# Two transformer layers on one core: first route stage inside the first attention block, and three smaller moves of work

**Profiler page.** How to read it: one execution, slowest core, us unless ns; L and a number is a source line. 1 busy time by engine, 2 the same in 40 slices (tenths; PEclk the granted TensorE clock), 3 DMA queues, 4 the chain that set the end, 5 groups by cost and what they waited for, 6 DMA issues and landing times. The chain is left out here.

```text
span 1240.8 us, 21244 instructions
## 1 busy us (share of the span) xinstructions
PE 1112.4 (90%) x5586; PEld 836.5 (67%) x5586; DVE 792.4 (64%) x2453; ACT 558.1 (45%) x1488; POOL 568.7 (46%) x550
## 2 busy tenths in 40 slices
PE   5759999999996999959999999997797999999980
PEld 5446667777785988836666777776465777888860
DVE  5768877656503666648888767624754675666648
ACT  2326676555601444437877666623112333444420
POOL 0656777565400666664444333202366443555530
PEclk9779999999997999989999999998897999999985
DMA  9622322222046666533333222102449943555556
GB/s 341 254 78 88 96 93 87 78 74 78 27 203 168 182 181 183 169 115 87 88 86 86 72 77 69 47 1 80 187 167 293 284 152 114 161 165 164 166 176 235
DMA packets 113407, 169.17 MB, mean 136 GB/s; under 512 B 16975, under 2 KB 82734, under 8 KB 112766
## 3 DMA queue, kind: packets, MB, share of 16 engines
q1 hardware_dynamic: 95822, 123.46, 33.5%
q0 software_dynamic: 15296, 42.26, 9.3%
q10 hardware_dynamic: 2176, 2.10, 0.5%
HBM read 103.96 MB, written 63.80 MB: 135 GB/s over the span
## 5 line engine op out<-in xcount | busy, mean ns | idle before, releaser
L1353 POOL DMA_INDIRECT yk_dram<-work,place x143 | 137.9, 964 | 174.4 <-ACT work L1445 73.1
L1385 PE MATMUL bank<-big_a,probsT 128*128 x760 | 200.3, 359 | 0.2 <-DVE probsT L1463 0.2
L989 PE MATMUL bank<-kT,qT 128*128 128x256 f32 (+3 forms) x512 | 170.2, 454 | 0.6 <-POOL qT L953 0.6
L1100 DVE TENSOR_REDUCE negmax<-bank 128x1 f32<-128x256 f32 (+3 forms) x256 | 116.1, 486 | 68.1 <-PE bank L991 66.7
L1189 ACT ACTIVATE probs<-bank,negmax 128x256 f32<-128x256 f32 (+3 forms) x256 | 133.3, 530 | 47.9 <-DVE negmax L1100 46.7
L934 POOL TENSOR_TENSOR parts<-wq,parts 128x256 fp32r<-128x256 f32 x64 | 48.9, 764 | 225.3 <-ACT parts L1180 225.3
L1023 PE MATMUL bank<-probsT,big_b 128*128 128x512 f32 (+3 forms) x512 | 148.5, 433 | 0.0
L1385 PEld LDWEIGHTS bank<-big_a,probsT 128*128 128x128 f32 x760 | 130.2, 194 | 21.6 <-issue 2.2
L1007 PE MATMUL bank<-const,probs 128*128 128x128 f32 x640 | 129.5, 276 | 12.1 <-issue 5.1
L973 PE MATMUL bank<-parts 128*128 128x512 f32 x256 | 116.6, 490 | 21.2 <-POOL parts L934 16.3
L1209 ACT ACTIVATE probsT<-bank,kh 128x512 f32<-128x512 f32 (+3 forms) x256 | 120.2, 526 | 28.4 <-PE bank L1007 25.3
(11 more groups left out here) (231 smaller groups left out, 2234.2 us busy)
## 6 DMA issues: line engine op xcount, KB each, us to landing
probs<-xs_dram SPq DMA_DIRECT2D x190, 132.0 KB, 2.4
work<-khT_dram SPq DMA_DIRECT2D x64, 256.0 KB, 3.3
xs_dram<-big_a SPq DMA_DIRECT2D x16, 792.0 KB, 11.1
wq<-in_wq SPq DMA_DIRECT2D x64, 128.0 KB, 2.3
big_a<-yk_dram SPq DMA_DIRECT2D x64, 128.0 KB, 2.1
big_a<-yk_dram SPq DMA_DIRECT2D x32, 256.0 KB, 6.5
big_a<-in_gu SPq DMA_DIRECT2D x1, 6144.0 KB, 18.3
stack_dram<-parts SPq DMA_DIRECT2D x24, 256.0 KB, 2.5
```

The costliest lines, as they stand in the source:

```text
L989: nc.tensor.matmul(s.ps[bank][:, at:at + w], s.qT[:, par, i * P:(i + 1) * P], s.kT[:, par, 0:w], start=True, stop=False)
L1100: v.tensor_reduce(s.negmax[:, par, i:i + 1], s.ps[bank][:, at:at + (i + 1) * P], AX.X, ALU.max, negate=True).then_inc(maxed, 1)
L1353: nc.gpsimd.indirect_dma_start(out=d["yk"], out_offset=bass.IndirectOffsetOnAxis(ap=s.place[:, i % PLACES:i % PLACES + 1], axis=0), in_=ou ...
L1385: mm = nc.tensor.matmul(s.ps[2 + i % 2][:, 0:W], rowsT[:, i % 2, k * P:(k + 1) * P], gu[:, k, bass.ds(e * W, W)], start=k == 0, stop=k == ...
```

**Old kernel.**

| | us |
|---|---|
| median of 3 runs (1241.28 to 1243.02) | 1242.52 |
| the profiled execution, its own time | 1242.63 |
| its span in the trace | 1240.8 |
| TensorE busy (PE) | 1112.4 (90%) |
| VectorE busy (DVE) | 792.4 (64%) |
| ScalarE busy (ACT) | 558.1 (45%) |
| GpSimd busy (POOL) | 568.7 (46%) |

**Reference program.**

```python
x = L0_attn_x
xn = _layernorm(x)
x = x + _L0_attn_ref(xn, ...) + _L0_ffn_ref(xn, ...)
xn = _layernorm(x)
x = x + _L1_attn_ref(xn, ...) + _L1_ffn_ref(xn, ...)

# _L0_attn_ref
q = (x @ Wq.T).reshape(b, n, H, D)
kv, kv_head, g = x @ Wkv.T, x @ Wkvh.T, x @ Wg.T
log_f_cumsum = jnp.cumsum(jnp.concatenate([zeros, jax.nn.log_sigmoid(g)], axis=1), axis=1)[:, :-1]
kv_head = jnp.cumsum(kv_head * jnp.exp(log_f_cumsum), axis=1)
k = jnp.einsum('bnd,bnh->bnhd', kv[..., :D], kv_head[..., :H])
v = jnp.einsum('bnd,bnh->bnhd', kv[..., D:], kv_head[..., H:])
scores = jnp.einsum('bnhd,bmhd->bhnm', rope(q), rope(k)) * scale    # causal, softmax, @ v, @ Wout

# _L0_ffn_ref
top_k_weights, top_k_indices = jax.lax.top_k(softmax(x @ gate), 4)
gate_up = jnp.einsum('TD,EDF->TEF', x, gate_up_proj)                # u * silu(g), @ down_proj, weighted sum
```

**Modification.** Route 0 is no block any more. Its parts are called from the attention block of batches 0 and 1 (`ahead`): the keys and the running sums ahead of the first query, and the choice of experts and slots in eight steps, one behind each of the units 0 to 7. The rope of the keys of batches 1 to 3 is spread over units 1 to 6 on GpSimd, and the scatters go to units 8 to 31. The experts' lag falls from 8 to 2 steps in the course of the block. In the second attention VectorE makes the first two low parts. In norm 1 VectorE does the sum of x. The aggregation of statistics follows each group of them.

```diff
+SCATTER_FROM, ROPE_KEY_FROM = 8, 1
+def route0(nc, s, d, sem, xs_zeroed):
...
+    def sync(sp):
+        sp.wait_ge(khT_ready, 4)
+        sp.dma_start(d["khT"], khT).then_inc(kh_out, 16)
+        sp.wait_ge(kh_out, 16)
+    def gpsimd(pool):
+        for step in range(4):
+            rope_key(pool, 0, step)
+    def gpsimd_in(pool, u, q_ready):
+        if ROPE_KEY_FROM <= u < ROPE_KEY_FROM + 2 * (BATCH - 1):
+            pool.wait_ge(q_ready, u + 1)
+            for step in range(2):
+                half = (u - ROPE_KEY_FROM) % 2
+                rope_key(pool, 1 + (u - ROPE_KEY_FROM) // 2, 2 * half + step)
+        if u == SCATTER_FROM:
+            pool.wait_ge(xs_zeroed, 16 * ZEROS)
+            pool.wait_ge(tagged, 1)
+            pool.wait_ge(slots_done, 1)
...
+    def scalar_keys(act):
+        a = nc.scalar.activation
+        key_out(act, 1)
+        act.wait_ge(summed, 1)
+        a(cum, te(SUMS[0][:, :]), ACT.Exp).then_inc(exp_ready, 1)
+        act.wait_ge(summed, 2)
+        a(s.kh[:], te(SUMS[1][:, :]), ACT.Copy).then_inc(kh_ready, 1)
...
+    def tensor_in(pe, u):
+        if u == 3:
+            pe.wait_ge(many_ready, 1)
+            for t in range(TILES):
+                mm = nc.tensor.matmul(COUNT[:, :], many[:, t, :], s.onesb[:], start=t == 0, stop=t == TILES - 1)
+            mm.then_inc(counted, 1)
...
+        def choose(u):
+            steps = (first_choices, lambda: choices(2), all_choices, tiles_of_experts, experts_of_tiles, tile_rows,
+                     ranks, slots)
+            if u < len(steps):
+                steps[u]()
...
@@ attention0, sync @@
+        if ahead:
+            for u in range(2):
+                sp.dma_start(s.wq[:, u], wq[:, u]).then_inc(w_in[u], 16)
+            ahead.sync(sp)
@@ attention0, gpsimd @@
-        split_low(0)
-        split_low(1)
+        if ahead:
+            ahead.gpsimd(pool)
+        if joined:
+            pool.wait_ge(wlow, 2)
+        else:
+            split_low(0)
+            split_low(1)
...
-            if not combining:
-                for k in (2 * (u % 2), 2 * (u % 2) + 1):
-                    scatter_tile(nc, s, d, 0, u // 2, gathered, (k,))
+            if ahead:
+                ahead.gpsimd_in(pool, u, q_ready)
+                per, first = NU - SCATTER_FROM, max(0, u - SCATTER_FROM)
+                for t, k in SCATTERS[len(SCATTERS) * first // per:
+                                     len(SCATTERS) * (first + (u >= SCATTER_FROM)) // per]:
+                    scatter_tile(nc, s, d, 0, t, gathered, (k,))
@@ attention0, tensor @@
+        if ahead:
+            ahead.tensor(pe)
         for u in range(2):
             query_waits(u)
...
+        if ahead:
+            pe.wait_ge(ahead.kp_out, BATCH)
...
             values(u - 1)
+            if ahead:
+                ahead.tensor_in(pe, u)
@@ attention0, vector @@
-        low_of_x(0)
+            for t in tiles:
+                dve.wait_ge(stat, t + 1)
+                v.bn_aggr(s.meanvar[:, t, :], s.stats[:, t, :]).then_inc(aggr, 1)
...
+        if ahead:
+            choose = ahead.vector(dve, lambda: low_of_x(0))
+        else:
+            low_of_x(0)
         if joined:
-            for j in range(len(joined.y_out)):
+            split_low(0)
+            split_low(1)
+            for j in range(4):
                 dve.wait_ge(joined.y_out[j], joined.landed[j])
         rotate(0)
...
             normalise(u)
+            if ahead:
+                choose(u)
@@ attention0, scalar @@
+        if ahead:
+            ahead.scalar_gains(act)
+            ahead.key_out(act, 0)
         high_of_x(0)
         split_high(0)
         split_high(1)
+        if ahead:
+            ahead.scalar_keys(act)
@@ expert @@
+    LAG_END, CATCH_UP = (2, 12) if layer == 0 else (2, 1)
+    def downs(i):
+        lag = max(LAG_END, LAG - max(0, i - LAG) // CATCH_UP)
+        return min(USED_TILES, max(0, i - lag + 1))
...
-            if i >= LAG:
-                down(i - LAG)
+            for n in range(downs(i - 1), downs(i)):
+                down(n)
@@ norm_block1 @@
-            for c in range(4):
-                pool.wait_ge(xn_ready, 4 * c + 4)
-                tiles = slice(4 * c, 4 * c + 4)
-                link(add(s.x[:, tiles], s.x[:, tiles], xn1[:, tiles], ALU.add))
...
+            for c in range(4):
+                tiles = slice(4 * c, 4 * c + 4)
+                link(v.tensor_tensor(s.x[:, tiles], s.x[:, tiles], xn1[:, tiles], ALU.add))
             dve.wait_ge(logits_done, 1)
```

More of the change, by code:

```diff
@@ L402, in route_block @@
     COUNT, ENDS, TILE_ROW = small[0:EXPERTS, 0:P], small[:, P:P + 2 * EXPERTS], small[:, 2 * P:2 * P + SLOT_TILES]
[L403 to L424, removed]
+    _, _, sg, su, sd = shared_weights(s)
+    xfT = s.big_b[:, 0:KC * TOKENS].rearrange("p (k n) -> p k n", k=KC)
+    silu, hid = s.probsT[:, 0:2 * SEQ].rearrange("p (a n) -> p a n", a=2), s.khb
+    rotate = attn1_view(s, "rotate").rearrange("p (a n) -> p a n", a=3)
+    wqs, wka, wkb, wv = (attn1_view(s, a).rearrange("p (k n) -> p k n", k=KC) for a in ("wqs", "wka", "wkb", "wv"))
+    bqs, bka, bkb, bv = (attn1_view(s, a) for a in ("bqs", "bka", "bkb", "bv"))
+    UP_BANK, V_BANK, Q_BANK, KA_BANK, KB_BANK, GATE_BANK = s.ps[2:8]
+    DOWN_BANKS = (RANK, small)
+    q_full, k_full = s.big_a[:, 0:SEQ], s.big_a[:, SEQ:2 * SEQ]
+    with signals(nc, "r1") as sem, ExitStack() as ctx:
         row_read = sem("row_read")
@@ L445, in route_block @@
-        block = ctx.enter_context(nc.Block())
[L447 to L477, removed]
+        joined = Buffers()
+        joined.moved, joined.stored, joined.projected, joined.taken = moved, stored, projected, taken
+        joined.x_added, joined.dropped, joined.early_in = x_added, dropped, early_in
+        attention = attention1(nc, s, d, lambda name: sem(f"{name}_c"), joined)
@@ new lines, in route_block, with _ @@
+        experts = expert(nc, s, d, 1, lambda name: sem(f"{name}_e1"), attention)
+        block = ctx.enter_context(nc.Block())
+        @block.sync
+        def _(sp):
+            gu, dn = d["gu1"].rearrange("(k p) n -> p k n", p=P), d["dn1"]
+            sp.dma_start(s.dn1[:, EARLY_DN1:], dn[:, EARLY_DN1:]).then_inc(early_in, 16)
+            sp.dma_start(s.gu1[:, 1, EARLY_GU1:], gu[:, 1, EARLY_GU1:]).then_inc(early_in, 16)
+            for b in range(BATCH):
+                q_hi, q_lo, k_hi, k_lo = (a.bitcast(F32) for a in parts1(s, b))
+                stack = d["stack1"][b]
+                sp.wait_ge(high_ready, 2 * b + 2)
+                sp.dma_start(stack[0, :, 0], q_hi).then_inc(stored[b % 2], 16)
+                sp.dma_start(stack[2, :, 0], q_hi).then_inc(stored[b % 2], 16)
+                sp.dma_start(stack[0, :, 1], k_hi).then_inc(stored[b % 2], 16)
+                sp.dma_start(stack[1, :, 1], k_hi).then_inc(stored[b % 2], 16)
+                if b == BATCH - 1:
+                    attention.first_stacks(sp)
+                sp.wait_ge(low_ready, 2 * b + 2)
+                sp.dma_start(stack[1, :, 0], q_lo).then_inc(stored[b % 2], 16)
+                sp.dma_start(stack[2, :, 1], k_lo).then_inc(stored[b % 2], 16)
+            for i in range(2):
+                sp.wait_ge(stored[i], 16 * 6 * BATCH // 2)
+            attention.sync(sp)
+            experts.sync(sp)
@@ new lines, in split_low @@
+            def split_low(b):
+                q_hi, q_lo, k_hi, k_lo = parts1(s, b)
+                pool.wait_ge(high_ready, 2 * b + 2)
+                if b >= 2:
+                    pool.wait_ge(stored[b % 2], 16 * 6 * (b // 2))
+                nc.gpsimd.tensor_tensor(q_lo, q_full, q_hi.bitcast(F32), ALU.subtract).then_inc(low_ready, 1)
+                nc.gpsimd.tensor_tensor(k_lo, k_full, k_hi.bitcast(F32), ALU.subtract).then_inc(low_ready, 1)
+            split_low(0)
+            pool.wait_ge(slots_done, 1)
@@ L512, in _ @@
+            pool.wait_ge(tagged, 1)
+            for b in range(1, BATCH):
+                for t, k in SCATTERS[EARLY * (b - 1) // 3:EARLY * b // 3]:
+                    scatter_tile(nc, s, d, 1, t, moved, (k,))
+                split_low(b)
+            attention.gpsimd(pool)
+            experts.gpsimd(pool)
         @block.scalar
@@ L518, in weights @@
                 a(shifted_top, shifted_top, ACT.Exp).then_inc(weights_exp, 1)
[L519 to L535, removed]
-                for c in range(4):
[L537 to L557, removed]
-                attention.scalar(act)
-                experts.scalar(act)
@@ new lines, in weights, with split_high @@
+                act.wait_ge(logits_shifted, 1)
+                a(s.logits[:], s.logits[:], ACT.Exp).then_inc(logits_exp, 1)
+            def split_high(b):
+                q_hi, _, k_hi, _ = parts1(s, b)
+                act.wait_ge(taken, 4 * b + 1)
+                if b >= 2:
+                    act.wait_ge(stored[b % 2], 16 * 6 * (b // 2))
+                a(q_hi, q_full, ACT.Copy).then_inc(high_ready, 1)
+                act.wait_ge(rotated, b + 1)
```

(144 more changed lines are left out.)

226 lines of the change are left out of this document (199 added, 27 removed).

**After the run.** The edit cost 0.92% of the run time.

The change made the kernel slower: 1251.84 us median of 10 runs (1247.16 to 1256.42) against 1240.02 us for the kernel before, measured again beside it. The ratio is 1.0092 (95% interval 1.0071 to 1.0114), about 11.4 us more. The profiled execution took 1261.22 us, more than any timed run, with a span of 1259.4 us: its trace shows where time is lost, the ratios show how much.

What follows compares the result with a forecast made beforehand. The prediction took TensorE to wait at three places for chains on other engines. Gains of 4.5 + 5.5 + 4.8 + 1 = 15.8 us led from 1242.5 to 1226.7 us; it forecast 1227 us, range 1219 to 1236.

Steps and rivals of the forecast that it cites:

- About 7 us delay the heads: First eight heads: of about 20 us routing vector work, 12 to 13 us fit VectorE's gaps, about 7 us delay.
- Added matmuls, 4 us: First eight heads: 4 us of added matmuls, partly together with the 7 us delay; first-stage net gain 4.5 us.
- First scores 11.5 us earlier: First route stage: first query weights queue behind zeroing writes, then key gains; scores at 72.5 instead of 83.94 us.
- Routing "not removed": First route stage: routing still has to be done, about 20 us of vector work going into eight heads of 7.2 us.
- The second attention, 5.5 us: Second attention's start: GpSimd's backlog empties some 6 us sooner and VectorE splits the first weights; net 5.5 us gained.
- norm 1 with the statistics, 5.8 us: Second norm: four residual adds fit VectorE's 7.0 us idle time, saving 4.8 us; earlier statistics aggregation gives about 1 us.
- The other side: First eight heads: starved TensorE, clock near half, 3 to 4 us longer each, 30 us lost, near 1250 us; slower 0.04.

Runs made afterwards that it cites:

- The three smaller moves alone: Kernel before, route 0 still a block, plus experts' lag to 2, VectorE splitting second attention's first weights, norm 1's x sum, earlier aggregation: 1231.81 us, ratio 0.9916.

**Why the prediction was wrong, and what made the kernel slower.**

The kernel took 0.9% longer (1251.8 us for 1240.0 us) because of where the routing of experts went. With all eight routing steps put ahead of the first scores, together with TensorE's small products for them, and nothing else of the change undone, it took 1224.7 us, a ratio of 0.985: the place of these steps costs 30 us. With GpSimd's wait for their result taken away alone (first scatter two units later) it took 1245.6 us, so about 9 of the 30 us (3.5 us either way) are that wait and about 21 us the steps themselves among the heads. The three smaller moves alone gave 1231.8 us, 10.4 us less than before. What is left is 8.2 us won by joining the blocks with the steps ahead (0.9916 to 0.9850, 3 us either way). These shares are differences of the same four times, so they add up by construction and do not check each other. In the traces of these two kernels the joined one was only 2.5 us ahead at unit 16.

The prediction was 1227 us, 1219 to 1236 us. Point by point:

- **"About 7 us delay the heads."** This is the step that failed. It took 20 us of vector work, pooled the gaps of eight heads (70 of 90 us busy) into 12 to 13 us, and let the rest delay. The trace shows 26.9 us between units 0 and 9, and 3.7 us up to unit 16. Of the 26.9 us, 3.0 us also stand between units 0 and 2 of the kernel with all steps ahead, so the joined start costs them and not the steps. The pooled sum left out three things.
  - *Each unit has its own gap.* VectorE has 1.42 us free in a unit of 7.21 us, ahead of the rotation; a step stood between the normalising of one unit and the maxima of the next, which ScalarE's exponents and then TensorE wait for. The second step took 4.8 us there, TensorE stood for 3.36 us, and its clock then fell to 0.50 of full speed; TensorE's unit 2, in which this fell, took 13.8 us. Gaps of later units that need nothing give none of it back, as TensorE has no time to spare there.
  - *The neighbour.* The same step took 2.0 us, and the unit 7.2 us, when the rope of the keys on GpSimd was left out (7.9 us less in all, 1244.8 us, 3.3 us either way). With the rope in place and the steps elsewhere the unit took 7.2 us as well: it is the pair that costs. The Trainium skill, "SBUF — State Buffer", section "Who interferes with whom", says that a VectorE operation on two tensors with both inputs in SBUF contends with GpSimd's reads, and that of two contenders one waits until the other ends. The trace agrees: both equality operations and the addition have two SBUF inputs, and they went from 2.0 to 4.8 us in all. The kernel before had shown it already: the same pair of equality operations took 3.14 us there, beside the same rope, so the 20 us of vector work were no fixed amount.
  - *The use of the result.* The prediction did not ask when GpSimd wants the slots. GpSimd works about a unit ahead of TensorE, came to its first scatter at 149.6 us and stood until 161.6 us; the low weights stand behind, and unit 8 to 9 took 16.4 us for 7.2 us. The late start of the scatters also put a third one into five units below 16, and three units there took 8.3 to 8.5 us; with two scatters below unit 16 and the steps ahead they all took 7.2 us. TensorE waited in them for VectorE, whose normalising took 3.1 to 3.3 us for 1.75 us beside GpSimd's delayed operations: the neighbour again.
- **"Added matmuls, 4 us."** About right: the counting products take 1.0 us behind unit 3, which took 1.2 us longer, and the rank products 1.9 us behind unit 6, which took 1.9 us longer. They are part of the 21 us.
- **First scores 11.5 us earlier.** The trace has 5.2 us, and 6.3 to 9.1 us in two runs with the same code up to there. The mechanism was as forecast: the first query weights arrive behind the zeroing writes, at 53.9 us, and ScalarE stands for them before the key gains, from which the factors `khT` of all heads are made. The size was off at least in part since TensorE, after 6.3 us of standing, ran the second running sum and the turning of its result at half speed (5.17 us for 2.76 us, and 3.58 us for 1.92 us). Where the granted clock of 50 to 70 us was 0.66 (the changed kernel, and the one without GpSimd's wait) the gain was 5.2 and 6.3 us; where it was 0.83 (the run without the rope) 9.1 us; and where it was 0.91, with the routing's products there too (all steps ahead, TensorE busy for 15.0 of the 20 us), 8.8 us.
- **Routing "not removed".** True, but not that it must then delay the heads. The routing had cost time where it was: in the kernel before the exponents for the key gains were ready at 51.8 us, VectorE made the product of gains only at 56.8 us, behind the choices of experts, and TensorE began the second running sum at 61.4 us, behind the counts and ranks. With all steps ahead in the joined kernel the exponents come at 57.8 us, since ScalarE waits for the query weights first, and the steps fill that wait: they hold up the running sum by 0.5 us.
- **The second attention, 5.5 us, and norm 1 with the statistics, 5.8 us.** Both held in the kernel with the smaller moves alone: in its trace 5.1 us were won between units 31 and 32 and 7.9 us from unit 63 to the end, and 10.4 us in all in the times, for 11.3 us forecast. In the changed kernel's trace the first of these was only 2.0 us, and 5.4 us with the steps ahead and two scatters below unit 16; why it varies was not looked for.
- **The other side.** The rival named most of the mechanism (inserted steps that starve TensorE, with the clock near half over eight heads, 30 us lost, 1250 us), and slower had a chance of 0.04. The clock was 0.89 over 90 to 150 us, not near half; half was granted only after the stops. The units 0 to 7 took 2.2 us longer each on average and unit 8 took 9.2 us longer, where the rival had 3 to 4 us in each.

Three things stay open. The steps among the heads were not tried one by one, so which of them makes up the rest of the 21 us is read from the trace alone. It was not tried whether the steps would cost less at another place in VectorE's unit, such as ahead of the rotation. And the profiled execution lies 9 us above the median; what made it so was not looked for, and the second attention lost 3.7 us in it, in single long units (one of 11.06 us); the kernel before has long units too, at other places and up to 9.36 us.

**What to carry to other kernels.**

Before work is moved off a serial stage, look which chain ends that stage and what stands in its way: work that fills a wait of that chain is nearly free where it is. Here the same routing held up the key gains by 0.5 us while ScalarE waited for weights, and cost 30 us among the heads. Spare time in a pipelined loop can't be pooled: compare each piece with the gap of its own unit, at its own place in the engine's order, with its duration as it is beside the neighbour engine. And ask for each result which engine wants it first and how far ahead that engine works. The Trainium skill, "Perfetto Trace Analysis", section "Optimization Strategy", says that interleaving stages with different limits may help; here the place chosen had TensorE busy for 90 of 90 us and VectorE for 70, and it did not.

**What the runs showed of the hardware.**

A pair of equality operations with both inputs in SBUF went from 1.29 us to 3.28 us beside GpSimd's products of keys. Four normalising operations of VectorE, each with one tensor input, took 1.27 us alone, 1.75 us in a steady unit, 3.3 us where GpSimd's low weights and query product came behind a third scatter, and 5.09 us beside four GpSimd products in a row. A stop of 3.36 us in a busy TensorE was followed by a granted clock of 0.50 for about 6 us, so a stop cost nearly twice its length: the unit took 6.5 us more. A scatter cost GpSimd 1.27 us, issue included; a third one in a unit of 7.21 us could push GpSimd's next operations beside that normalising and lengthen the unit by 1.3 us, and from unit 17 on, where a unit takes 8.94 us, it lengthened none.
